# An attention and expert kernel on eight cores: output weights loaded between the experts' weights, modulation matmuls moved to the end of setup, spare matmuls added at the high scores, low normalisations divided anew

## The chip, the cores and the metric

The kernel runs on all 8 NeuronCores of one Trainium2 chip. Each core holds one of eight sequences of 256 tokens by 128 channels and computes it alone; nothing is exchanged. The metric is device time in microseconds of the slowest core, as the median of several executions. One more execution was profiled; its rows come from the slowest of its cores, core 5, unless another core is named.

## The reference

Two layers follow one another, each of them attention and then a mixture of experts, around a residual x. Six vectors per layer (two shifts, two scales, two gates) come from a conditioning vector.

```python
mod = (silu(c) @ wmod).reshape(8, 6, 1, -1)          # sa, ca, ga, sb, cb, gb
g = (2 * (g >= 0) - 1) * maximum(abs(g), 0.25)       # for ga and gb
x = x + ga * attn(layernorm(x) * (1 + ca) + sa)
x = x + gb * experts(layernorm(x) * (1 + cb) + sb)

# attention of layer 0: 16 heads of 64, 256 tokens
q, k = rope(q), rope(k)
scores = q @ k.T / 8
kerple = -softplus(log_p) * log1p(softplus(log_a) * abs(i - j))
refined = gelu(concat_heads(scores, kerple) @ w1 + b1) @ w2 + b2   # over the heads of one (i, j)
weights = softmax(causal(scores + kerple + refined))
out = (weights @ v) @ w_o
```

Layer 0's experts are 8 (hidden 352, gated by silu, top 2), layer 1's attention has 16 heads of 8 with 4 key groups, and layer 1's experts are 4 layers of 4 (hidden 512, gelu, top 2).

## The kernel before, in words

Each engine has its own instruction list, written out by hand, and semaphores tie the lists together. TensorE (PE) multiplies in float32; every matmul of the source shows as two or more passes in the trace (x2, x4). A list is executed in order, so a wait holds up all that stands behind it on that engine. SyncE (SP) issues nearly all DMAs from one list.

**Setup** (about 0 to 23 us). Tokens are normalised, the shift and scale of layer 0's attention come from `setup.pe(pe, 0)` (three matmuls with one moving column each, line 1318), then queries and keys are projected quad by quad (four heads; `pe_project`, L451), turned by VectorE and GpSimd (`dve_rope` L464, `pool_rope` L472), and the scores of the low half of the tokens are taken (`pe_score(pe, 0, g)`, L496; ScalarE copies them out in `act_scores`, L514). Six spare matmuls on a zero tile (`keep_warm`, L133) close it.

**Low steps.** `STEPS` lists runs of eight query rows ("units"). The first six steps hold the 16 units of the low half of the tokens, the following 16 steps one unit each of the high half. A step transposes scores (`pe_transpose`, L561), ScalarE and VectorE copy the two halves (`act_ta` L571, `dve_tb` L576), PE runs the small network (`pe_hidden` L589, gelu on ScalarE L597, `pe_logits` L605), and VectorE adds the bias and takes the row maximum (`dve_logits` L619). Among the low steps stand the projections left over and the values (`pe_values` L527, ScalarE copies L532); `v_done` counts these.

**High scores.** `pe_score(pe, 1, g)` writes PSUM banks 0 to 3 and 4 to 7 by turns; ScalarE and VectorE copy (`act_scores`, `dve_scores` L520, counted in `s_act` and `s_dve`). ScalarE also takes the exponentials of the low half (`act_exps` L635; its table of functions is loaded ahead of the first), and VectorE and GpSimd share the multiplication by the inverse sums: `by_pool(g)` says how many of a group's four units GpSimd takes.

**High steps.** Sixteen steps, one unit each, in which `at` counts from 0. Among them: the low half's probabilities are turned (`pe_turn` L674), the modulation matmuls of parts 1 and 2 stand at `at` 1 and 3 (`setup.pe`, L1318: three and six matmuls of one column), their results are scaled and made gates by VectorE at `at` 0, 2 and 4 (`dve_scales` L1331, `dve_gates` L1342 to L1347), and at `at` 8 (`EARLY_AT`) follow the low half's heads (`pe_heads` L712, copied by `dve_heads` L718), their output projection (`pe_out` L726, which waits for the DMA of `w_o`), the residual (`dve_x` L732) and the mean of the next normalisation (L157).

**Places and the DMA order.** The modulation weights and the tables of distances lie in the place of the experts' weights (`e0_place`), so SP waits for all three parts of the modulation (`setup.done`) before it loads layer 0's experts, in four loads of two experts (L1405). `w_o` shares its tile with the value weights, so it waits for `v_done` (L1407), and it stands behind the four loads:

```python
sp.wait_ge(setup.done, len(setup.PARTS))
for i in range(E0 // 2):
    sp.dma_start(e0.w[:, 2 * i:2 * i + 2], ...).then_inc(e0.w_loaded[i], 16)
sp.wait_ge(a0.v_done, 2 * HALVES)
sp.dma_start(a0.w_o, d["w_o0"]).then_inc(a0.o_loaded, 16)
```

**The tail.** The rest of the high half, the experts of layer 0, attention 1 and the sixteen experts of layer 1 follow, from about 95 us to the end.

Of the kernel before, what the change touches and what calls it, by code (L numbers as in the profile page):

```python
# [296 lines left out]
class Attention0:  # L297
# [352 lines left out]
    def by_pool(self, g):  # L650
        return 2 if g < GROUPS // 2 else int(g in self.POOL_GROUPS)

# [623 lines left out]
class Setup:  # L1276


    def __init__(self, k):
# [5 lines left out]

        self.ps = (k.bank[7], k.bank[3], k.bank[3])
        self.w_loaded = [k.sem(f"wmod_loaded{l}") for l in range(3)]
# [24 lines left out]
    def pe(self, pe, part):  # L1312
        l, first, last = self.PARTS[part]
        pe.wait_ge(self.silu_ready, 1)
        pe.wait_ge(self.w_loaded[part], 16)
        since(pe, self.copied, part)
        for n in range(3 * first, 3 * last):
            mm = pe.matmul(self.ps[part][:, n:n + 1], self.wmod[:, l, n, :], self.silu[:, l:l + 1], start=True, stop=True)  # L1318
        mm.then_inc(self.done, 1)
# [6 lines left out]
    def dve_scales(self, dve, part):  # L1326

        l, first, last = self.PARTS[part]
        cols = slice(3 * first, 3 * last)
        dve.wait_ge(self.done, part + 1)  # L1330
        dve.tensor_copy(self.k.mod[:, l, cols], self.ps[part][:, cols]).then_inc(self.copied, 1)  # L1331
# [18 lines left out]
def build(nc, k):  # L1350
# [41 lines left out]
    def _(sp):  # L1392
# [9 lines left out]
        sp.dma_start(e0.w_last, d["e0_last"]).then_inc(e0.small_loaded, 16)  # L1402
        sp.wait_ge(setup.done, len(setup.PARTS))
        for i in range(E0 // 2):
            sp.dma_start(e0.w[:, 2 * i:2 * i + 2], d["e0_w"][:, 2 * i:2 * i + 2]).then_inc(e0.w_loaded[i], 16)  # L1405

        sp.wait_ge(a0.v_done, 2 * HALVES)  # L1407
        sp.dma_start(a0.w_o, d["w_o0"]).then_inc(a0.o_loaded, 16)
        sp.dma_start(a1.flat, d["a1_w"]).then_inc(a1.w_loaded, 16)
# [61 lines left out]
    def _(act):  # L1471
# [24 lines left out]
        for g in range(1, GROUPS // 2):  # L1496
            a0.act_exps(act, g)
        a0.act_ta(act, STEPS_LOW)
        for n in range(STEPS_LOW, len(STEPS)):
# [41 lines left out]
    def _(dve):  # L1541
# [29 lines left out]
        for n in range(STEPS_LOW):  # L1571
# [4 lines left out]
            if n >= 1:  # L1576
                a0.dve_logits(dve, n - 1)
        for g in range(GROUPS // 2 - 1):
            a0.dve_negate(dve, g)
# [11 lines left out]
        for n in range(STEPS_LOW, len(STEPS)):  # L1591
# [5 lines left out]
            if at == 0:  # L1597
                a0.dve_weights(dve, GROUPS // 2 - 1)
                setup.dve_gates(dve, 0)
            if at == 2:  # L1600
                setup.dve_scales(dve, 1)
                setup.dve_gates(dve, 1)
            if at == 4:
                setup.dve_scales(dve, 2)
                setup.dve_gates(dve, 2)
            if 1 <= at <= GROUPS // 2:
# [160 lines left out]
    def _(pe):  # L1767
        pe.wait_ge(dve_set, 1)
        keep_warm(pe, k, 4)
        pe.wait_ge(k.x_loaded, 16)  # L1770
# [3 lines left out]
        keep_warm(pe, k, 1)  # L1774
        norms[0].pe_var(pe, AT_A0)
        norms[1].pe_var(pe, AT_A0)
        setup.pe(pe, 0)
# [4 lines left out]
        for g in range(QUADS):  # L1782
            a0.pe_project(pe, 0, g)
            if g == 2:

                pe.wait_ge(norms[1].normed, 1)
                pe.wait_ge(setup.copied, 1)
            if g >= 2:
                a0.pe_score(pe, 0, g - 2)
        for g in range(2):  # L1790
            a0.pe_project(pe, 1, g)
            a0.pe_score(pe, 0, QUADS - 2 + g)


        keep_warm(pe, k, 6, b[3])
        a0.pe_transpose(pe, 0)
# [12 lines left out]
        for g in range(1, QUADS):  # L1809
            a0.pe_score(pe, 1, g)  # L1810

        a0.pe_transpose(pe, STEPS_LOW)
        for n in range(STEPS_LOW, len(STEPS)):
# [4 lines left out]
            if at == 1:  # L1818
                a0.pe_turn(pe, 0)
                setup.pe(pe, 1)  # L1820
            if at == 3:
                setup.pe(pe, 2)
            if at >= 1:
# [264 lines left out]
```

## Time and profile before

| what | us |
|---|---|
| three executions | 272.59, 259.87, 258.7 |
| their median | 259.87 |
| the profiled execution | 261.37 |
| its span on core 5, from first to last instruction | 258.7 |
| spans of the eight cores | 251.4 to 258.7 |

The profiled execution's time is that of its slowest core with 2.67 us around the span. Times inside rows count from the start of that core's span.

### The profile page before, as it was taken

The page shows a single profiled execution, that of the slowest core. Times are in us where ns is not written, and L with a number is a line of the kernel's source. Part 1 is how long each engine was busy: PE and PEld are TensorE (multiplying, and loading weights), DVE is VectorE, ACT ScalarE, POOL GpSimd, SP SyncE. Part 2 cuts the span into 40 slices and gives each one's busy share as a digit, 9 for nine tenths or more (in the row PEclk, how much of TensorE's full clock was granted, in tenths as well). Part 3 has the DMA queues.
Part 4 walks back from the last instruction along what each step waited for, and adds up shares of the span by engine and source line. Part 5 has one row for each costly group of instructions (what it writes and reads, how often), then busy time and mean ns, then how long its engine had stood idle before and what let it go on. Part 6 is the DMA issues. An engine that isn't in the chain of part 4 may idle for free.

```text
span 258.7 us, 5570 instructions; the slowest of 8 cores (251.4 to 258.7 us)
## 1 busy us (share of the span) xinstructions
PE 236.7 (91%) x1940; PEld 206.1 (80%) x1940; DVE 144.4 (56%) x610; ACT 127.7 (49%) x382; POOL 75.8 (29%) x135
## 2 busy tenths in 40 slices
PE   6998997499991999999999999999899999999995
PEld 5987546378761765899999997878798999999994
DVE  2476626633550268874788777598354445344532
ACT  6523357631264165920213473686454556655663
POOL 4485401310000030110301122056016654465432
PEclk9999999755698699999999999999999999999999
DMA  6769920000799000999900000000000000000000
GB/s 157 221 129 213 203 52 0 3 0 0 222 271 360 15 1 3 289 281 294 408 34 3 0 0 4 0 3 0 4 0 4 0 0 3 0 4 1 3 10 11
DMA packets 8219, 20.73 MB, mean 80 GB/s; under 512 B 1696, under 2 KB 6048, under 8 KB 7552
## 3 DMA queue, kind: packets, MB, share of 16 engines
q1 hardware_dynamic: 7328, 19.27, 26.5%
q10 hardware_dynamic: 864, 1.12, 1.5%
q8 instruction: 15, 0.25, 0.4%
q14 instruction: 12, 0.10, 0.1%
HBM read 17.37 MB, written 0.13 MB: 68 GB/s over the span
## 4 chain that ended last, share of the span: by engine, by line
PE 70%; DMA 7%; DVE 7%; ACT 7%; issue 4%; POOL 2%; SPq 1%; POOLq 0%; DVEq 0%
PE bank L1188 10%; PE bank L1214 10%; PE bank L806 7%; PE bank L589 6%; DMA w_v_o<-in_w_o 6%; PE bank L838 3%; PE bank L126 3%; ACT logits_probs L635 3%; PE bank L451 3%; PE bank L157 3%; PE bank L605 2%; PE bank L133 2%; PE bank L726 2%; PE bank L1084 2%; PE bank L1318 2%
## 5 line engine op out<-in xcount | busy, mean ns | idle before, releaser
L1198 ACT ACTIVATE scores<-bank,pars 128x128 f32<-128x128 f32 x128 | 36.5, 370 | 22.0 <-PE bank L1188 21.9
L181 POOL TENSOR_TENSOR rstd<-var_plus_eps,neg_half 128x1 f32<-128x1 f32 x16 | 8.9, 554 | 92.4 <-DVE var_plus_eps L176 92.4
L1188 PE MATMUL bank<-scores,e_w 128*128 128x128 f32 x256 | 34.6, 278 | 0.0
L1214 PE MATMUL bank<-scores,e_w 128*128 128x128 f32 x256 | 33.9, 276 | 0.0
L1188 PEld LDWEIGHTS bank<-scores,e_w 128*128 128x128 f32 x256 | 31.1, 192 | 0.5 <-POOL scores L1168 0.2
L1214 PEld LDWEIGHTS bank<-scores,e_w 128*128 128x128 f32 x256 | 31.0, 192 | 0.0
L571 ACT ACTIVATE e_w<-bank 64x256 f32<-64x256 f32 (+4 forms) x22 | 7.4, 338 | 41.0 <-PE bank L561 41.0
L589 PE MATMUL bank<-e_w,mlp_w 128*128 128x256 f32 (+4 forms) x88 | 24.4, 408 | 2.6 <-ACT e_w L571 1.2
L806 PE MATMUL bank<-qk,e_w 128*128 128x128 f32 (+1 forms) x192 | 26.0, 278 | 0.0
L806 PEld LDWEIGHTS bank<-qk,e_w 128*128 128x128 f32 (+1 forms) x192 | 22.9, 182 | 0.7 <-issue 0.3
L1237 DVE SCALAR_TENSOR_TENSOR scores<-bank,pars,scores 128x128 f32<-128x128 f32 x32 | 11.2, 350 | 21.4 <-PE bank L1214 17.6
L589 PEld LDWEIGHTS bank<-e_w,mlp_w 128*128 128x128 f32 x88 | 17.2, 229 | 7.0 <-ACT e_w L571 3.4
L815 ACT ACTIVATE rope_parts<-bank 128x256 f32<-128x256 f32 (+1 forms) x24 | 9.1, 380 | 25.3 <-PE bank L806 20.5
L1010 ACT ACTIVATE logits_probs<-logits_probs 128x128 f32<-128x128 f32 (+1 forms) x32 | 14.2, 444 | 3.7 <-DVE logits_probs L1000 3.7
L576 DVE COPY e_w<-bank 64x256 f32<-64x256 f32 (+4 forms) x22 | 8.3, 379 | 13.0 <-PE bank L561 12.6
L1026 POOL TENSOR_SCALAR logits_probs<-logits_probs 128x128 f32<-128x128 f32 (+1 forms) x9 | 7.1, 797 | 27.4 <-DVE logits_probs L1034 27.4
L647 POOL TENSOR_SCALAR logits_probs<-logits_probs,inv_row_sum 128x32 f32<-128x32 f32 (+5 forms) x10 | 6.2, 627 | 30.2 <-DVE inv_row_sum L656 30.2
L133 PE MATMUL bank<-spare 128*128 128x128 f32 x80 | 14.0, 313 | 1.0 <-DVE spare L1542 1.0
L605 PE MATMUL bank<-hidden,mlp_w 128*64 128x256 f32 (+4 forms) x88 | 13.9, 398 | 0.5 <-ACT hidden L597 0.5
L597 ACT ACTIVATE hidden<-bank,cols 128x512 f32<-128x512 f32 (+4 forms) x22 | 13.1, 596 | 2.0 <-PE bank L589 1.9
L133 PEld LDWEIGHTS bank<-spare 128*128 128x128 f32 x80 | 12.0, 221 | 1.7 <-DVE spare L1542 1.0
L635 ACT ACTIVATE logits_probs<-logits_probs,neg_row_max 128x32 f32<-128x32 f32 (+7 forms) x32 | 12.8, 402 | 0.0
(167 smaller groups left out, 482.4 us busy)
## 6 DMA issues: line engine op xcount, KB each, us to landing
e_w<-in_e_w SPq DMA_DIRECT2D x4, 2048.0 KB, 20.1
e_w<-in_e_w SPq DMA_DIRECT2D x4, 960.0 KB, 12.3
e_w<-kerple_shifted SPq DMA_DIRECT2D x2, 1024.0 KB, 14.2
a_w<-in_a_w SPq DMA_DIRECT2D x1, 1041.0 KB, 17.9
e_w<-in_w_qk SPq DMA_DIRECT2D x4, 256.0 KB, 7.2
e_w<-kerple_shifted SPq DMA_DIRECT2D x2, 256.0 KB, 5.1
w_v_o<-in_w_v SPq DMA_DIRECT2D x1, 512.0 KB, 8.4
w_v_o<-in_w_o SPq DMA_DIRECT2D x1, 512.0 KB, 15.9
```

The lines of the kernel that those rows point to most:

```text
L133: pe.matmul((k.spare_ps if bank is None else bank)[:, 0:P], k.spare, k.spare, start=True, stop=True)
L589: mm = pe.matmul(side_by_side(self.hid_ps[n % 2][:, a * w:a * w + w], STEPS[n]), weights, step_columns(values, STEPS[n]), start=True, stop ...
L597: act.activation(self.hid[:, n % 2, 0:2 * w], self.hid_ps[n % 2][:, 0:2 * w], ACT.Gelu, bias=self.cols[:, 3:4])\
L605: mm = pe.matmul(self.step_ps(n)[64 * half:64 * half + 64, 0:w], self.w2, self.hid[:, n % 2, half * w:half * w + w], start=False, stop=Tru ...
L635: op = act.activation(self.probs[:, cols], self.probs[:, cols], ACT.Exp, bias=self.neg[:, u:u + 1], accum_out=self.tot[:, u:u + 1])
L806: mm = pe.matmul(self.up_place(h, u)[:, j, a, :], self.w[:, e, c0:c0 + n], self.xe[:, e, :], start=True, stop=True)
L815: act.activation(self.tanh[0:self.rows(u), at % 2], self.up_place(h, u)[:, :, 0, :], ACT.Tanh, scale=0.5)\
L1010: op = act.activation(self.probs[:, at % self.SLOTS, cols], self.masked[:, at % self.MASKED, cols], ACT.Exp, scale=-1.0, bias=self.low[:, ...
L1188: mm = pe.matmul(self.h_ps[g % self.UPS][:, P * fc:P * fc + P], self.w[:, i // HALVES, e, P * fc:P * fc + P], self.xe[:, g % self.XS, :], ...
L1198: op = act.activation(self.hid[:, g % self.HS, fc, :], self.h_ps[g % self.UPS][:, P * fc:P * fc + P], ACT.Gelu, bias=self.par(i // HALVES, ...
L1214: mm = pe.matmul(self.y_ps[g % 2][:, 0:P], self.w[:, i // HALVES, e, F1 + P * fc:F1 + P * fc + P], self.hid[:, g % self.HS, fc, :], start= ...
L1237: dve.scalar_tensor_tensor(self.tw[:, e, :], self.y_ps[g % 2][:, 0:P], self.par(i // HALVES, 2 * E1 + e), self.comb[:, i % HALVES, e, :], ...
```

## The change

It has eight edits. (1) `w_o` is loaded after the second of the four loads of experts' weights, and the wait on `v_done` goes with it; SP also waits for the two tables (`tabs`), since the experts' weights now overwrite the distances earlier. (2) The matmuls of modulation parts 1 and 2 move from the high steps to the end of setup, in place of the six spare matmuls; part 2 gets other columns of bank 3, so that its wait on the copy goes. (3) Their scales and gates move to the low steps, at `n` 2, 3 and 4. (4) The low scores come one place later in PE's list, so that a projection stands ahead of each. (5) Six spare matmuls stand ahead of the first high transposition, behind a wait for four of VectorE's copies. (6) ScalarE calls Gelu once on a spare cell after the low exponentials, ahead of the first `act_ta` of the high half. (7) GpSimd takes three, not two, of the four units of a low group. (8) The spares at the start are six, not four, and one more stands between the two variances.

```diff
     def by_pool(self, g):
-        return 2 if g < GROUPS // 2 else int(g in self.POOL_GROUPS)
+        return 3 if g < GROUPS // 2 else int(g in self.POOL_GROUPS)
...
-        self.ps = (k.bank[7], k.bank[3], k.bank[3])
+        self.ps = (k.bank[7], k.bank[3], k.bank[3][:, 8:])
...
         pe.wait_ge(self.w_loaded[part], 16)
-        since(pe, self.copied, part)
...
-        dve.wait_ge(self.done, part + 1)
+        dve.wait_ge(self.done, part + 1 if part == 0 else len(self.PARTS))
...
         sp.wait_ge(setup.done, len(setup.PARTS))
+        sp.wait_ge(a0.tabs, 2)
         for i in range(E0 // 2):
             sp.dma_start(e0.w[:, 2 * i:2 * i + 2], d["e0_w"][:, 2 * i:2 * i + 2]).then_inc(e0.w_loaded[i], 16)
-
-        sp.wait_ge(a0.v_done, 2 * HALVES)
-        sp.dma_start(a0.w_o, d["w_o0"]).then_inc(a0.o_loaded, 16)
+            if i == 1:
+                sp.wait_ge(a0.v_done, 2 * HALVES)
+                sp.dma_start(a0.w_o, d["w_o0"]).then_inc(a0.o_loaded, 16)
+
...
         for g in range(1, GROUPS // 2):
             a0.act_exps(act, g)
+        setup.act_table(act, ACT.Gelu)
         a0.act_ta(act, STEPS_LOW)
...
             if n >= 1:
                 a0.dve_logits(dve, n - 1)
+            if n == 2:
+                setup.dve_gates(dve, 0)
+                setup.dve_scales(dve, 1)
+            if n == 3:
+                setup.dve_gates(dve, 1)
+                setup.dve_scales(dve, 2)
+            if n == 4:
+                setup.dve_gates(dve, 2)
...
                 a0.dve_weights(dve, GROUPS // 2 - 1)
-                setup.dve_gates(dve, 0)
-            if at == 2:
-                setup.dve_scales(dve, 1)
-                setup.dve_gates(dve, 1)
-            if at == 4:
-                setup.dve_scales(dve, 2)
-                setup.dve_gates(dve, 2)
...
-        keep_warm(pe, k, 4)
+        keep_warm(pe, k, 6)
...
         norms[0].pe_var(pe, AT_A0)
+        keep_warm(pe, k, 1)
         norms[1].pe_var(pe, AT_A0)
...
-            if g >= 2:
-                a0.pe_score(pe, 0, g - 2)
+            if g >= 3:
+                a0.pe_score(pe, 0, g - 3)
         for g in range(2):
             a0.pe_project(pe, 1, g)
-            a0.pe_score(pe, 0, QUADS - 2 + g)
-
-
-        keep_warm(pe, k, 6, b[3])
+            a0.pe_score(pe, 0, QUADS - 3 + g)
+        a0.pe_score(pe, 0, QUADS - 1)
+        setup.pe(pe, 1)
+        setup.pe(pe, 2)
         a0.pe_transpose(pe, 0)
...
+        pe.wait_ge(a0.s_dve, 4)
+        keep_warm(pe, k, 6, b[0])
         a0.pe_transpose(pe, STEPS_LOW)
...
                 a0.pe_turn(pe, 0)
-                setup.pe(pe, 1)
-            if at == 3:
-                setup.pe(pe, 2)
```

## Rows read from the trace of the kernel before

**Rows 1.** Page, part 2: granted clock of TensorE, tenths, 40 equal slices.

```profile
PEclk9999999755698699999999999999999999999999
```

**Rows 2.** Chain that ended last, in order of time: start, us, what.

```profile
61.01 2.66 PE bank L1318 x12
...
67.05 15.91 DMA w_v_o<-in_w_o
...
119.36 1.79 PE bank L726 x16
121.60 0.48 PE bank L157 x2
```

**Rows 3.** Timeline, high steps: start, us, engine, line, operation [idle before <- releaser].

```profile
48.80 1.41 PE L589 MATMUL bank<-e_w,mlp_w 128*128 128x160 f32 x4 [0.76 <-ACT e_w L571]
51.13 1.41 PE L589 MATMUL bank<-e_w,mlp_w 128*128 128x160 f32 x4 [0.47 <-ACT e_w L571]
55.76 1.44 PE L589 MATMUL bank<-e_w,mlp_w 128*128 128x160 f32 x4
...
73.71 1.00 PE L589 MATMUL bank<-e_w,mlp_w 128*128 128x224 f32 x4
75.20 1.92 PE L712 MATMUL bank<-scores,v 128*64 128x128 f32 x32
...
83.01 3.78 PE L726 MATMUL bank<-qk,w_v_o 128*128 128x128 f32 x16 [5.88 <-DMA w_v_o<-in_w_o]
87.82 1.61 PE L589 MATMUL bank<-e_w,mlp_w 128*128 128x224 f32 x4
```

**Rows 4.** Timeline, high scores, PE and ACT.

```profile
47.57 0.47 PE L561 MATMUL bank<-cols,scores 128*128 128x128 f32 x2 [2.08 <-issue]
48.42 0.28 ACT L571 ACTIVATE e_w<-bank 64x160 f32<-64x160 f32 x1
51.01 1.28 ACT L597 ACT_TABLE_LOAD   x1
```

**Rows 5.** Page, part 6: DMA issues, count, KB each, us to landing.

```profile
e_w<-in_e_w SPq DMA_DIRECT2D x4, 960.0 KB, 12.3
```

**Rows 6.** Windows of core 5: stretch, length, busy of five engines, clock, DMA, GB/s.

```profile
34.00:36.00 2.00, 2.00 (x8) 1.11 (x8) 0.94 (x7) 0.84 (x3) 0.00 (x0) 1.00 0.08 25
```

**Rows 7.** Timeline, end of setup, PE.

```profile
20.20 0.73 PE L496 MATMUL bank<-qk 32*128 32x128 f32 x16
20.86 1.60 PE L133 MATMUL bank<-spare 128*128 128x128 f32 x12
22.40 0.43 PE L561 MATMUL bank<-cols,scores 32*128 32x32 f32 x4
23.52 0.68 PE L589 MATMUL bank<-e_w,mlp_w 128*128 128x128 f32 x4 [0.69 <-DVE e_w L576]
```

**Rows 8.** Timeline, core 3, setup: the modulation matmuls of part 0.

```profile
5.87 0.81 PE L1318 MATMUL bank<-silu_c,e_w 128*128 128x1 f32 x6
```

**Rows 9.** Windows of core 3, PE: stretch, length, busy, granted clock, DMA, GB/s.

```profile
8.00:9.00 1.00, 1.00 (x8) 0.65 0.91 323
...
11.00:12.00 1.00, 1.00 (x8) 0.65 0.68 264
```

**Rows 10.** Timeline of VectorE: a wait in the low steps; one gate instruction.

```profile
36.65 0.06 DVE L618 MEMSET wait_cell<- 128x1 f32 x1 [0.95 <-PE bank L605]
...
59.05 0.15 DVE L1342 SCALAR_TENSOR_TENSOR gate_magnitude<-mod 128x1 f32<-128x1 f32 x1
```

**Rows 11.** Timeline of POOL: two units of a low group.

```profile
47.65 1.10 POOL L647 TENSOR_SCALAR logits_probs<-logits_probs,inv_row_sum 128x96 f32<-128x96 f32 x2 [0.88 <-DVE inv_row_sum L656]
```

**Rows 12.** Timeline of core 4's PE, high steps at the full clock.

```profile
64.68 0.82 PE L589 MATMUL bank<-e_w,mlp_w 128*128 128x192 f32 x4
...
66.65 0.89 PE L589 MATMUL bank<-e_w,mlp_w 128*128 128x192 f32 x4 [0.37 <-issue]
...
69.97 0.99 PE L589 MATMUL bank<-e_w,mlp_w 128*128 128x224 f32 x4
```

## The prediction

> **What bounds the kernel now.** I read the page first, part 2. PE is busy nearly everywhere, so only places where it waits or runs slowly have something to give. The reader is to see the clock: it falls to about half from the eighth of the 40 slices (each 6.47 us) to the eleventh and again around the fourteenth [rows 1]. Next comes the chain of waits, between those slices. It goes from the twelve single-column modulation passes at 61 us over SP's queue to the DMA of `w_o`, which takes 15.91 us to land because it stands behind four loads of experts, and from there to the output projection [rows 2]. Last comes the timeline there. PE begins the low half's heads at 75.20, is done at 77.1, and stands 5.88 us until `w_o` lands; the projection then takes 3.78 us [rows 3], where the same sixteen passes take 1.79 us at the full clock [rows 2]. So two things bound the stretch from 48.8 to 87.8 us: a transfer that is asked for late, and a clock at half. Everything behind 88 us is PE-dense and unchanged by the edits; what is won before it is won at the end.
>
> **The change, part by part.** The sums are made against the profiled execution, 261.37 us: core 5's span of 258.7 and 2.67 around it. The median of the runs shown is 259.87, 0.6% less, and I scale by that at the end.
>
> *High steps up to at 8: -6.7 us.* Now they take from 48.80 to 73.71, that is 24.9 us [rows 3]. At the full clock, core 4 shows 1.97 us from one step to the next, and 3.32 us for the two after it [rows 12]. At half clock core 5 shows 2.33 us for the first step and 4.63 for the second [rows 3]; the second has six single-column passes in it, which go away (2.66/12, or 0.22 us each [rows 2], so 1.3), leaving 3.3. Whether the clock falls is the main question. In the kernel before PE stood 2.08 us, did one transposition of 0.47, and stood until 48.80 [rows 3, 4], and the clock fell. After the change PE has six spare matmuls there (twelve passes, 1.60 us at the full clock [rows 7]), but a new wait follows them: the table of Gelu, 1.28 us [rows 4], and one call on a spare cell (an estimate of 0.2 from the 0.28 of a small copy [rows 4]) now stand between the last exponential and `act_ta`, which `pe_hidden` waits for. ScalarE is what ends last there: its copy begins at 48.42, while PE's transposition, begun at 47.57, is ready at 48.04 [rows 4]. So PE stands some 2.4 us between its transposition and the first high step, about as long as the gap after which the clock fell. I take it that it falls again, but returns after about 10 us, as the modulation matmuls no longer stand in the steps: three steps at half, 2.33 + 3.3 + 3.3, and five at full, 3 x 1.97 + 3.32, together 18.2 instead of 24.9. Bounds: 14.7 if it never falls (1.55 for the first step, by core 4's later steps, five of 1.97, 3.32) and 22.3 if it is at half for 20 us.
>
> *The table ahead of `act_ta`: +1.5.* ScalarE's list is in order, so the high steps begin 1.28 + 0.2 later. The same load stood at 51.01, behind the second copy [rows 4], where PE's first hidden layers covered it; what goes there was mostly off the path, so I count nothing back. Bounds 0 and +1.5. The Trainium skill ("ScalarE: Activation LUTs", Rules for kernel authors) says to budget about 2.7 us for each switch of tables; the row measures 1.28 us, and the measurement decides [rows 4]. By 2.7 the time would come out 1.4 us higher.
>
> *From at 8 to the next hidden layer: -7.7, and -0.6.* Now 73.71 to 87.82, 14.1 us [rows 3]. With `w_o` there, heads begin 1.49 us after the hidden layer and take 1.92 [rows 3]; VectorE's second copy holds PE perhaps 0.3 (estimate, from its copies of 512 columns); the projection at full clock and the residual up to the mean take 121.60 - 119.36 = 2.24 [rows 2], and the hidden layer follows within 0.5 of that. Sum 6.4, so 7.7 less. That layer then takes 1.00 instead of 1.61 [rows 3]. Is `w_o` there? SP sends two loads of 960 KB ahead of it and then waits for `v_done`, which PE reaches ahead of its high scores, so before the 47.57 of the transposition behind them [rows 4], shifted by 1.3 + 1.5 as below. The DMA engines are idle from 34 us [rows 6], and such a load lands in 12.3 us in the median, beside three others [rows 5]. So `w_o` lands before 63, over 10 us ahead of its use near 75. The other experts' loads hide likewise.
>
> *End of setup: +1.3.* Eighteen single-column passes replace twelve spares. Core 3 shows 0.81 us for six, 0.135 each [rows 8]: 2.4 against 1.60 [rows 7], +0.8. The last score waits for ScalarE's copy of the one before it and comes last in PE's list, so one score, 0.73 [rows 7], joins the path. Against that stands the 0.69 us that the first hidden layer waits for VectorE today [rows 7], of which I count 0.2 as cover. Bounds +0.3 and +2.
>
> *The clock in the low steps: +1.5.* Single-column passes seem poor at keeping the clock. In core 3 six of them near 6 us, with waits around, came before a fall inside the ninth microsecond, and the clock rose inside the twelfth [rows 8, 9]: 3.4 us at half. The new end of setup has eighteen and two waits where spares stood. A like spell in the dense low steps, where work takes about 1.7 times as long at half (3.3 against 1.97 for a step), would lose 3.4 x (1 - 1/1.7) = 1.4, say 1.5. Bounds 0 and +4.
>
> *At nothing.* Sixteen gate and scale instructions at about 0.15 us enter the low steps, at most six in one, 0.9 us; VectorE waits 0.95 us for PE in these [rows 10]. Without that cover each step would grow by up to 0.9. GpSimd's third unit costs it 0.55 us [rows 11] in a stretch where it waits; VectorE gets 0.2 to 0.3 back per group, behind ScalarE's chain. The longer warm-up at the start adds up to 0.3 or brings the clock back earlier for up to 0.6.
>
> Sum: -6.7 + 1.5 - 7.7 - 0.6 + 1.3 + 1.5 = -10.7, so 250.7 against 261.37, and 249.3 against the median.
>
> **Rivals.** *The clock holds at the high scores.* For it: the twelve spare passes fill most of the 2.08 us gap. Against it: the new wait behind them. Time: high steps 14.7 instead of 18.2, so 245.8; with the low steps' spell gone as well, 244.3.
>
> *The clock falls for long.* For it: core 5 itself shows it low over four slices [rows 1]. Against it: there the twelve passes at 61 us stood in the way. Time: 22.3 instead of 18.2, so 253.4.
>
> *`w_o` still comes late*, because something ahead in SP's list (the wait on `tabs`, the first two loads) holds it. Then the change doesn't do what it says, and the 5.9 us stall stays with about 2 us of slow projection: 257. Against it: idle DMA engines from 34 us [rows 6].
>
> *Slower: the clock goes at the end of setup and stays down.* Place: from the single-column passes at 22 us through low steps, scores and high steps. Price: about 6 us in the 16 us of low steps (their dense part by 1.7, less their waits), 4.1 in the high steps to at 8, and 1.3 per step after it (3.3 - 1.97). From 249.3 - 1.5 that is 258 at at 8; from the second slow step after it on, about 73 us, the kernel is slower than before, and with seven slow steps it stands at 267. For it: the fall in core 3's setup [rows 9]. Against it: that spell ended under dense projections, and low steps are dense too.
>
> **How the numbers follow.** Forecast 0.50, clock holds 0.25, falls for long 0.17, `w_o` late 0.03, slower 0.05. A measurement of this kernel tells about 2% from no change, here 254.7 and 265.1 us. The forecast and the first rival are faster by that but for 0.02; of the long fall I give 0.13 to faster and the rest to the same; `w_o` late is the same; of the slower case 0.02 lies within 2%. That makes 0.86, 0.11 and 0.03. The range goes from 243.5 (below it little of the first rival) to 255.5, which holds the long fall with the upper bounds of setup.
>
> **What would show it.** In the new profile, the projection should follow the heads with no wait for a DMA; `w_o` should be issued before the high scores; no single-column passes should stand behind 25 us; the first high hidden layer should begin later than 48.80, near 53; a table load should stand ahead of the first high copy; the clock should be at half for some 10 us from about there, and in some cores for a few us after setup. I am wrong if the clock holds throughout (then near 244), if the low steps lose more than 4 us, or if a DMA wait stands anywhere in the first 90 us behind x.

## The result and the profile after

The changed kernel takes 252.74 us in the median, the kernel before 259.82 in the same comparison; the ratio is 0.9736, with a 95% interval of 0.9689 to 0.9783. Medians here are of all executions; the ratios, here and below, leave out those in which the cores of one die ran at a lower clock (here one of each kernel, 271.46 and 272.59 us). The forecast was 249.3 us, with a range of 243.5 to 255.5. The profiled execution takes 253.1 us, and its span is 250.4, now on core 3. Below, rows come from core 5, as before, unless another is named.

Part 2 of the page after, the clock in 40 slices of 6.26 us (core 3): against [rows 1] the long low stretch at the high scores has become one dip, and a new dip stands in the fifth slice, at the end of setup.

```profile
PEclk9999679996899999999999999999999999999999
```

The windows of core 5 after (stretch, length, busy time of five engines, granted clock, share of DMA, GB/s) say the same: half clock for much of the first low steps and of the first high steps, and the full clock from 64 us on.

```profile
20.00:30.00 10.00, 8.65 (x58) 7.69 (x59) 4.01 (x6) 2.20 (x5) 2.51 (x4) 0.68 1.07 220
50.00:64.00 14.00, 10.77 (x48) 7.82 (x47) 4.94 (x18) 6.14 (x22) 4.46 (x9) 0.65 0.43 133
64.00:80.00 16.00, 15.44 (x125) 11.86 (x124) 8.95 (x34) 9.58 (x29) 0.00 (x0) 0.98 0.00 1
```

The timeline of PE after, end of setup, answers to [rows 7]. The last score has a new wait of 0.81 us, eighteen single-column passes take 2.17 where twelve spares took 1.60, and the first hidden layer starts at 24.74 and takes 1.20 instead of 0.68: the clock is at half.

```profile
20.79 0.73 PE L496 MATMUL bank<-qk 32*128 32x128 f32 x16 [0.81 <-ACT scores L514]
21.45 2.17 PE L1317 MATMUL bank<-silu_c,e_w 128*128 128x1 f32 x18
23.55 0.63 PE L561 MATMUL bank<-cols,scores 32*128 32x32 f32 x4
24.74 1.20 PE L589 MATMUL bank<-e_w,mlp_w 128*128 128x128 f32 x4 [0.56 <-DVE e_w L576]
```

At the high scores (answering to [rows 4]) the spares run, then the transposition, then PE stands 2.50 us. The second fence, ScalarE, shows why: the table load and its call stand ahead of the copy.

```profile
49.30 1.60 PE L133 MATMUL bank<-spare 128*128 128x128 f32 x12
51.17 0.47 PE L561 MATMUL bank<-cols,scores 128*128 128x128 f32 x2 [0.27 <-issue]
54.14 1.30 PE L589 MATMUL bank<-e_w,mlp_w 128*128 128x160 f32 x4 [2.50 <-ACT e_w L571]
```

```profile
52.36 1.28 ACT L1298 ACT_TABLE_LOAD   x1
53.65 0.20 ACT L1298 ACTIVATE first_call<-first_call 128x1 f32<-128x1 f32 x1
53.76 0.28 ACT L571 ACTIVATE e_w<-bank 64x160 f32<-64x160 f32 x1
```

From at 8 on (answering to [rows 3]) the projection follows the heads without a wait and takes 2.02 us, not 3.78. SP issued `w_o` at 42.34, over 30 us ahead of its use, and core 5's list of DMA issues has it landing in 3.5 us.

```profile
72.73 0.99 PE L589 MATMUL bank<-e_w,mlp_w 128*128 128x224 f32 x4
73.56 0.36 PE L561 MATMUL bank<-cols,scores 128*128 128x128 f32 x2
73.84 0.55 PE L605 MATMUL bank<-hidden,mlp_w 128*64 128x192 f32 x4
74.22 1.92 PE L712 MATMUL bank<-scores,v 128*64 128x128 f32 x32
76.15 2.02 PE L726 MATMUL bank<-qk,w_v_o 128*128 128x128 f32 x16
```

```profile
42.34 0.33 SPq L1408 DMA_DIRECT2D w_v_o<-in_w_o  x1
```

```profile
w_v_o<-in_w_o SPq DMA_DIRECT2D x1, 512.0 KB, 3.5
```

The gates stand in the low steps now, behind a wait of VectorE for PE that is still there (answering to [rows 10]).

```profile
35.19 0.06 DVE L618 MEMSET wait_cell<- 128x1 f32 x1 [1.15 <-PE bank L605]
...
35.87 0.15 DVE L1341 SCALAR_TENSOR_TENSOR gate_magnitude<-mod 128x1 f32<-128x1 f32 x1
```

Core 3 (answering to [rows 8]) waits 2.82 us for setup's first modulation weights, so its first projection starts at 12.63 instead of core 5's 9.68.

```profile
9.61 1.41 PE L1317 MATMUL bank<-silu_c,e_w 128*128 128x1 f32 x6 [2.82 <-DMA e_w<-in_wmod]
```

One table carries the rest of the text. The stages are cut at starts of PE groups: first projection, first low hidden layer, first high hidden layer, the hidden layer of the high step with `at` = 8 ("at 8"), the next one, end of span. Each entry is the median of eight cores in the profiled execution, in us, the extremes behind it where they matter. The last column counts the cores that fall to half clock at the end of setup, and in the high scores or steps up to at 8.

| kernel | ratio (95%) | setup | low | to at 8 | at 8 to next | rest | half: setup, high |
|---|---|---|---|---|---|---|---|
| before | 1 | 13.6 | 25.3 | 21.4 (20.9-24.9) | 14.1 (10.0-16.6) | 170.4 | 0, 8 |
| after | 0.9736 (0.9689-0.9783) | 15.4 | 29.1 | 18.3 (17.0-18.6) | 6.2 | 170.1 | 8, 8 |
| e1 | 0.9713 (0.9674-0.9751) | 13.6 | 25.3 | 21.7 (20.9-25.0) | 6.2 | 170.3 | 0, 8 |
| e2 | 0.9613 (0.9581-0.9646) | 15.2 | 27.6 | 17.9 (14.5-18.7) | 6.2 | 170.0 | 8, 6 |
| e3 | 0.9655 (0.9622-0.9688) | 15.1 | 28.7 | 18.4 (16.6-18.8) | 6.2 | 170.1 | 8, 8 |
| e4 | 0.9758 (0.9717-0.9800) | 17.9 (15.4-18.5) | 27.8 (26.8-29.3) | 18.5 | 6.2 | 170.1 | 6, 8 |
| e5 | 0.9669 (0.9615-0.9724) | 14.0 | 28.8 (26.8-29.9) | 18.5 (16.6-18.6) | 6.2 | 170.0 | 7, 8 |
| e6 | 0.9714 (0.9652-0.9776) | 15.0 | 29.1 | 17.8 (14.4-19.5) | 6.2 | 170.2 | 8, 8 |
| e7 | 0.9567 (0.9520-0.9613) | 13.6 | 25.6 | 18.6 (17.5-19.7) | 6.2 | 170.2 | 0, 8 |
| e8 | 0.9411 (0.9369-0.9453) | 13.6 | 25.3 | 16.6 | 6.2 | 170.2 | 0, 0 |
| e9 | 0.9793 (0.9746-0.9840) | 13.6 | 25.3 | 16.6 | 14.8 (13.7-15.7) | 170.7 | 0, 0 |
| e10 | 0.9513 (0.9472-0.9555) | 14.6 | 28.5 | 14.3 | 6.2 | 170.0 | 8, 0 |
| e11 | 0.9456 (0.9410-0.9502) | 14.0 | 27.8 | 14.5 | 6.2 | 170.0 | 8, 0 |
| e12 | 0.9365 (0.9326-0.9405) | 13.6 | 25.5 | 15.2 | 6.2 | 170.3 | 0, 0 |

So the change wins 7.9 us from at 8 to the next layer, 3.1 in the high steps and 0.3 behind them, and gives back 1.8 in setup and 3.8 in the low steps (differences of these medians; the slowest core's are others).

### The profile page after: what moved, and what is told of

Its sections match the earlier page's. It is cut to its first block, busy times and chain, and to the rows that moved or that the text cites. A ratio compares the mean times of both kernels' runs of the same rounds, so it can differ in the third digit from the quotient of the medians.

```text
span 250.4 us, 5584 instructions; the slowest of 8 cores (247.3 to 250.4 us)
## 1 busy us (share of the span) xinstructions
PE 232.1 (93%) x1946; PEld 202.4 (81%) x1946; DVE 143.6 (57%) x606; ACT 127.8 (51%) x383; POOL 77.5 (31%) x139
## 4 chain that ended last, share of the span: by engine, by line
PE 74%; ACT 8%; DVE 7%; issue 5%; DMA 3%; POOL 1%; POOLq 0%; ACTq 0%; DVEq 0%
PE bank L1188 11%; PE bank L1214 10%; PE bank L589 8%; PE bank L806 8%; PE bank L605 4%; DMA e_w<-in_wmod 3%; PE bank L451 3%; PE bank L838 3%; PE bank L126 3%; ACT logits_probs L635 3%; PE bank L561 3%; PE bank L712 2%; PE bank L133 2%; PE bank L1084 2%; PE bank L157 2%
## 5 line engine op out<-in xcount | busy, mean ns | idle before, releaser
L1198 ACT ACTIVATE scores<-bank,pars 128x128 f32<-128x128 f32 x128 | 36.5, 370 | 21.8 <-PE bank L1188 21.7
L589 PE MATMUL bank<-e_w,mlp_w 128*128 128x256 f32 (+4 forms) x88 | 23.4, 394 | 4.2 <-ACT e_w L571 3.0
L1237 DVE SCALAR_TENSOR_TENSOR scores<-bank,pars,scores 128x128 f32<-128x128 f32 x32 | 11.2, 351 | 21.4 <-PE bank L1214 17.5
L589 PEld LDWEIGHTS bank<-e_w,mlp_w 128*128 128x128 f32 x88 | 16.0, 215 | 8.7 <-issue 4.8
L571 ACT ACTIVATE e_w<-bank 64x256 f32<-64x256 f32 (+4 forms) x22 | 7.4, 337 | 29.3 <-PE bank L561 29.3
L815 ACT ACTIVATE rope_parts<-bank 128x256 f32<-128x256 f32 (+1 forms) x24 | 9.1, 379 | 25.3 <-PE bank L806 20.5
L647 POOL TENSOR_SCALAR logits_probs<-logits_probs,inv_row_sum 128x32 f32<-128x32 f32 (+5 forms) x14 | 7.9, 579 | 30.1 <-DVE inv_row_sum L656 30.1
L133 PE MATMUL bank<-spare 128*128 128x128 f32 x86 | 15.7, 322 | 1.0 <-DVE spare L1544 1.0
L133 PEld LDWEIGHTS bank<-spare 128*128 128x128 f32 x86 | 13.4, 229 | 1.7 <-DVE spare L1544 1.0
L605 PE MATMUL bank<-hidden,mlp_w 128*64 128x256 f32 (+4 forms) x88 | 13.0, 374 | 0.5 <-ACT hidden L597 0.5
L464 DVE TENSOR_TENSOR e_w<-bank,rope 128x1024 f32<-128x1024 f32 x8 | 9.8, 1225 | 5.3 <-PE bank L451 4.9
```

What stands on the lines that cost most here:

```text
L133: pe.matmul((k.spare_ps if bank is None else bank)[:, 0:P], k.spare, k.spare, start=True, stop=True)
L464: dve.tensor_tensor(self.parts[:, g % 2], places, tables, ALU.mult).then_inc(self.rope_parts, 1)
L589: mm = pe.matmul(side_by_side(self.hid_ps[n % 2][:, a * w:a * w + w], STEPS[n]), weights, step_columns(values, STEPS[n]), start=True, stop ...
L605: mm = pe.matmul(self.step_ps(n)[64 * half:64 * half + 64, 0:w], self.w2, self.hid[:, n % 2, half * w:half * w + w], start=False, stop=Tru ...
L815: act.activation(self.tanh[0:self.rows(u), at % 2], self.up_place(h, u)[:, :, 0, :], ACT.Tanh, scale=0.5)\
L1198: op = act.activation(self.hid[:, g % self.HS, fc, :], self.h_ps[g % self.UPS][:, P * fc:P * fc + P], ACT.Gelu, bias=self.par(i // HALVES, ...
```

## The experiments

Three sets of four kernels ran, each set beside its own runs of the kernel before: e1 to e4, e5 to e8, e9 to e12. Ratios across sets compare less sharply than within one.

**e1: only the load of `w_o`, in the kernel before.** Does that alone carry the gain?

```diff
+        sp.wait_ge(a0.v_done, 2 * HALVES)
+        sp.dma_start(a0.w_o, d["w_o0"]).then_inc(a0.o_loaded, 16)
         sp.wait_ge(setup.done, len(setup.PARTS))
         for i in range(E0 // 2):
...
-        sp.wait_ge(a0.v_done, 2 * HALVES)
-        sp.dma_start(a0.w_o, d["w_o0"]).then_inc(a0.o_loaded, 16)
```

> The kernel before with one edit: the output weights are loaded as soon as the values are done, ahead of the wait for the modulation and of the four loads of experts. Modulation matmuls, spares, table and split stay as before. Theory (the late transfer was most of the gain): PE no longer stands 5.9 us ahead of the projection, which then runs at the full clock, so about 8 us less on a core like core 5 of before; the clock fall at the high scores stays with its 10 to 20 us, and the second fall, near 80 us, goes. Ratio to before 0.967 to 0.972, so at least as fast as the whole change. Rival (the gain came from the other edits, chiefly the modulation passes leaving the high steps): within 1% of before, with the wait passed on to the loads of experts.

Measured 253.04 us, as fast as the whole change. At 8 to the next layer takes 6.2 us, every other stage is that of the kernel before. The net gain is as large as that of `w_o` alone; what the other edits give and take adds up to nothing that can be measured here.

**e2: the change without the early table load.**

```diff
-        setup.act_table(act, ACT.Gelu)
         a0.act_ta(act, STEPS_LOW)
```

> The kernel after, without the early call of Gelu: the table is loaded where the first gelu of the high steps needs it. Theory (the early load delays the first high step by 1.5 us and makes the gap in which the clock falls): the first high hidden layer begins 1.5 us earlier relative to the low exponentials, the six spares now fill most of the gap, and the clock holds or falls on few cores only; ratio to before 0.955 to 0.960 if it holds. If the clock falls all the same, 0.968. Rival (the load was hidden before it was moved, and comes back between the second copy and the first gelu): 0.972 to 0.976, like the whole change, with PE waiting for the first gelu.

Measured 250.45 us. The stage that ends with the first high hidden layer falls by 1.5 us, the load's 1.28 and the call's 0.20, and in two of eight cores the clock then holds at the high scores (14.5 us to at 8); the ratio lies between the two that were expected. In the other six it still falls, with 0.99 us of idle time left behind the transposition and 0.47 behind the next. The early load covered nothing: where it stood before, PE's hidden layers hid it.

**e3: the change without its six spares at the high scores.**

```diff
-        pe.wait_ge(a0.s_dve, 4)
-        keep_warm(pe, k, 6, b[0])
         a0.pe_transpose(pe, STEPS_LOW)
```

> The kernel after, without the six spare matmuls (and their wait) ahead of the first high transposition. Theory (the spares don't help, since the clock falls anyway in the gap behind them): ratio to before like the whole change, 0.971 to 0.976, the clock falls at most 3.4 us earlier. Rival (the spares shorten the spell at half clock): 3 us slower or more, ratio 0.985.

Measured 251.45 us, not slower than with them. The ratio of 0.9655 lies below the expected 0.971 to 0.976, but the median of the eight cores' spans is 248.8 us with the spares and without. All eight cores fall either way: the spares bought nothing where they stood.

**e4: the change with six spares behind the eighteen passes.**

```diff
         setup.pe(pe, 1)
         setup.pe(pe, 2)
+        keep_warm(pe, k, 6, b[3][:, 2 * P:])
         a0.pe_transpose(pe, 0)
```

> The kernel after, with the six spare matmuls of the end of setup put back behind the eighteen single-column passes (another part of bank 3). Theory (the clock falls at the end of setup because the spares were replaced by single-column passes): the spell of 6.8 us at half near 22 to 34 us goes on most cores, the low steps take 26.8 us instead of about 29 from their first hidden layer to the first high one, and 1.6 us are paid for the spares: about 1 us less than the whole change, ratio 0.968 to 0.972. Rival (the clock falls because of the waits of the moved low scores): the spell stays and the spares cost 1.6 us, ratio 0.979.

Measured 254.34 us: the theory's "most cores" failed, as six of eight still fall. Four cores have low steps of 26.8 us. Two of these keep the clock at the end of setup, as core 3's timeline (first fence) shows; in the other two it falls for 3.4 us inside the row of passes, the spares run at half, and setup takes 17.9 us. In five of the six the fall begins inside the row, ahead of the spares: in core 0 (second fence) at 23.4, so that the spares take 2.91 us.

```profile
19.36 2.17 PE L1317 MATMUL bank<-silu_c,e_w 128*128 128x1 f32 x18
21.39 1.58 PE L133 MATMUL bank<-spare 128*128 128x128 f32 x12
...
23.91 0.68 PE L589 MATMUL bank<-e_w,mlp_w 128*128 128x128 f32 x4 [0.56 <-DVE e_w L576]
```

```profile
21.82 2.58 PE L1317 MATMUL bank<-silu_c,e_w 128*128 128x1 f32 x18
24.26 2.91 PE L133 MATMUL bank<-spare 128*128 128x128 f32 x12
```

The 26.8 us are 25.3 plus the table's 1.5: without the half clock the low steps cost nothing else. Spares behind the passes come too late.

**e5: the change with the low scores in their old order**, so without the 0.81 us wait.

```diff
-            if g >= 3:
-                a0.pe_score(pe, 0, g - 3)
+            if g >= 2:
+                a0.pe_score(pe, 0, g - 2)
...
-            a0.pe_score(pe, 0, QUADS - 3 + g)
-        a0.pe_score(pe, 0, QUADS - 1)
+            a0.pe_score(pe, 0, QUADS - 2 + g)
```

> The changed kernel with the low scores back in the order of the kernel before (each quad's score one projection earlier), so that the last score ahead of the 18 modulation passes no longer waits 0.81 us for the exponentials. Theory A (the row of 18 single-column passes, 2.17 us, is what the clock falls after): the spell of half clock from 21.5 to 27 us stays in all cores, the six low steps keep 28.6 to 29.7 us, ratio 0.973 +- 0.004. Rival B (the 0.81 us wait ahead of them is what lets it fall): the spell is gone, the low steps take 26.8 us (25.3 + 1.5 for the table), the time falls by 2 to 2.5 us, ratio 0.964.

Measured 251.61 us. Theory A holds for seven cores: the clock falls without the wait too, though for 3.4 us in three of them. One core keeps it, with low steps of 26.8. So the single-column passes in place of the spares are the cause. That the wait ahead lengthens the fall is not shown: without it the fall lasts 6.8 us in six cores of e11, with it 3.4 us in four of e10. Nor is the wait behind the row needed. In core 2 the clock falls at 21.67, inside the row, with no wait of more than 0.15 us between 13.9 us and the 0.65 us (from 22.72) behind the row, and in six cores of the changed kernel too the fall begins inside the row.

```profile
19.82 2.34 PE L1317 MATMUL bank<-silu_c,e_w 128*128 128x1 f32 x18
22.09 0.63 PE L561 MATMUL bank<-cols,scores 32*128 32x32 f32 x4
23.38 1.19 PE L589 MATMUL bank<-e_w,mlp_w 128*128 128x128 f32 x4 [0.65 <-DVE e_w L576]
```

What neither expected was that setup falls by 1.3 us in the median. The order itself costs half of that: where the clock holds until the first low hidden layer, setup takes 14.75 us with the new order (e3, core 4) and 14.04 with the old (e5, core 1), and one score is 0.73. The rest is not taken apart; in the changed kernel the clock falls ahead of that layer in all cores, in e5 in four.

**e6: the edits costed at nothing undone** (`by_pool` 2, the spares at the start as before, the gates back in the high steps; the scales stay in the low steps).

```diff
-        return 3 if g < GROUPS // 2 else int(g in self.POOL_GROUPS)
+        return 2 if g < GROUPS // 2 else int(g in self.POOL_GROUPS)
...
-        keep_warm(pe, k, 6)
+        keep_warm(pe, k, 4)
```

> The changed kernel with the edits that the prediction cost at nothing undone: 2 groups of the low normalisations on GpSimd instead of 3 each, 4 spare matmuls at the start and none between the variances, and the gates back in the high steps. Theory: they are worth nothing, ratio 0.9736 +- 0.004, no stage of the table moves by more than 0.3 us. Rival: the low steps are held by VectorE's normalisations, so they grow by 0.5 to 1 us, ratio 0.977; or the spares at the start cost setup what they take (3 x 0.27 us), ratio 0.970.

Measured 252.24 us, 0.9714. The low steps are 29.1 us with and without: nothing, as costed. The stage medians in front of and behind them moved by 0.4 and 0.6; the falls of the clock differ there from core to core (3.4 to 17.1 us at the high scores). So the bound of 0.3 was too tight. The edits were undone together, and what each is worth alone is not shown.

**e7: `w_o` early, and the modulation in the idle time at the high scores**, not at the end of setup. SP's wait on `tabs`, PSUM places and the waits of `dve_scales` are those of the change.

```diff
+        pe.wait_ge(a0.s_dve, 4)
+        setup.pe(pe, 1)
+        setup.pe(pe, 2)
         a0.pe_transpose(pe, STEPS_LOW)
...
-                setup.pe(pe, 1)
-            if at == 3:
-                setup.pe(pe, 2)
```

> The kernel before with the output weights loaded early (as in e1) and the 18 modulation passes taken out of the high steps and put into the 2 us in which TensorE has nothing to do behind the last high score; setup, the table and the low steps are those of the kernel before. Theory: setup 13.6, low steps 25.3, at 8 to the next hidden layer 6.2, as in e1, and the stretch from the first high step to at 8 falls from 20.9 to 24.9 us to the 18.3 to 18.6 us of the changed kernel (the passes cost nothing in the gap); time 246 to 247 us, ratio 0.948 +- 0.006. Rival (clock): passes of one column in the gap leave the clock down for longer, 13.7 us or more as in half of the cores of e1, the stretch stays at 20 us or more, ratio 0.960 to 0.970.

Measured 248.86 us. In the median the high steps take 18.6 us, near the 18.3 of the change, while setup stays where it was and the low steps take a little more (25.6 us). But three cores have 13.7 us at half, and steps of 19.6 us, so it lies between theory and rival: eighteen passes of one column fill the time, and do not hold the clock. In five cores it falls inside the row, before the idle time of 0.62 us behind the transposition; core 0's row, with the fall at 47.14, takes 2.82 us instead of 2.17.

```profile
45.82 2.82 PE L1317 MATMUL bank<-silu_c,e_w 128*128 128x1 f32 x18 [0.41 <-DVE scores L520]
```

**e8: `w_o` early, the modulation left in the high steps, and twelve spares in the idle time around the first of them.**

```diff
+        pe.wait_ge(a0.s_dve, 4)
+        keep_warm(pe, k, 7, b[0])
         a0.pe_transpose(pe, STEPS_LOW)
+        keep_warm(pe, k, 3, b[0])
...
                 a0.pe_transpose(pe, n + 1)
+            if at == 0:
+                keep_warm(pe, k, 2, b[0])
```

> The kernel before with the output weights loaded early (as in e1), the modulation passes left in the high steps, and 12 spare 128-column matmuls in the idle time of TensorE around the first high steps: 7 behind the last score, 3 behind the first transposition, 2 behind the second. Theory (the clock falls after the idle 2 us and 0.8 us there, and work of many columns in them holds it): no spell of half clock in most cores, the stretch from the first high step to at 8 takes 16 to 17 us instead of 20.9 to 24.9, time 245 to 247 us, ratio 0.945 +- 0.006. Rival (spares don't hold it, as the six in the changed kernel didn't): spells of 6.8 us or more in all cores, stretch at 18.5 us or more, ratio 0.957 to 0.975.

Measured 244.73 us. The granted clock is 1.000 in all eight cores over the whole span of the profiled execution. The timeline of core 4 shows no wait of more than 0.15 us between the spares and the second hidden layer, and the first hidden layers at 0.78 and 0.77 us, not 1.41 [rows 3].

```profile
45.09 1.83 PE L133 MATMUL bank<-spare 128*128 128x128 f32 x14
47.03 0.47 PE L561 MATMUL bank<-cols,scores 128*128 128x128 f32 x2
47.44 0.94 PE L133 MATMUL bank<-spare 128*128 128x128 f32 x6
48.27 0.78 PE L589 MATMUL bank<-e_w,mlp_w 128*128 128x160 f32 x4
48.88 0.45 PE L561 MATMUL bank<-cols,scores 128*128 128x128 f32 x2
49.26 0.71 PE L133 MATMUL bank<-spare 128*128 128x128 f32 x4
49.81 0.77 PE L589 MATMUL bank<-e_w,mlp_w 128*128 128x160 f32 x4
```

The eighteen passes that had seemed worth moving cost 0.73 and 1.50 us here, at the full clock. What followed the idle 2.08, 0.76 and 0.47 us [rows 3, 4] cost more than they did: in the median 21.7 us to at 8 in e1, 16.6 here. The Trainium skill ("TensorE: Matmul & The Clock Gate", A second HAM failure mode: psum-queue depth-cycling) describes a bf16 kernel whose short idle times between groups of matmuls made the clock go to and fro between its levels. The trace agrees in so far as the granted clock of the whole span, 0.958 to 0.979 in the cores of e1, is 1.000 with such times filled.

**e9: the twelve spares alone, `w_o` where it was.** The edit is that of e8 without e1's.

> The kernel before with the 12 spare matmuls of e8 around the first high steps and nothing else; the output weights are still queued behind the second modulation part. Theory A (two chains end at the projection at step 8: the dense steps, which the clock sets, and modulation, release and load of the output weights; with the clock held the first takes 16.6 us, but the second, whose passes end 8.5 us after the first high step in e8 instead of 14.9, still lands its 512 KB some 8 us late): at 8 to the next hidden layer stays at 13 to 15 us, ratio 0.980 +- 0.006. Rival B (the gains of clock and weights add up): e8 over e1, 0.9411 / 0.9713 = 0.969. Rival C (the load takes back everything): 1.0.

Measured 254.90 us, 0.9793: theory A; the interval, 1.6% to 2.5% faster, holds neither B nor C. The clock now holds up to at 8, and the projection stands 7.51 us for `w_o`, longer than the 5.88 of [rows 3], and the clock falls in that wait (3.78 us for the projection).

```profile
67.52 1.92 PE L712 MATMUL bank<-scores,v 128*64 128x128 f32 x32
76.95 3.78 PE L726 MATMUL bank<-qk,w_v_o 128*128 128x128 f32 x16 [7.51 <-DMA w_v_o<-in_w_o]
```

Alone the two cures are worth 2.9% and 2.1%, together 5.9%: two chains meet at the projection, and each cure leaves the other chain.

**e10: the whole change, with spares behind the first high transposition too.**

```diff
         keep_warm(pe, k, 6, b[0])
         a0.pe_transpose(pe, STEPS_LOW)
+        keep_warm(pe, k, 9, b[0])
...
+            if at == 0:
+                keep_warm(pe, k, 2, b[0])
```

> The whole change with 11 spare matmuls more at the high scores: its 6 ahead of the first high transposition, 9 behind it (2.4 us, against the 2.5 us idle while ScalarE loads its table and copies), 2 behind the second. Theory (its own 6 spares end before the idle 2.5 us that lets the clock fall, so they stand in the wrong place): no spell at the high scores in most cores, first high step to at 8 14.5 us instead of 18.3 to 18.6, setup and low steps as in the changed kernel, time 248.8 us, ratio 0.957 +- 0.006. Rival (the clock is already lost by the spell at the end of setup or by the exponentials, spares come too late): spells of 6.8 us or more stay, ratio 0.968 or more.

Measured 247.34 us. No core falls at the high scores, and to at 8 takes 14.3 us. The change's six spares stood ahead of the transposition and were not enough; with the 2.50 us of idle time behind it filled as well, and 0.47 us behind the next, the clock holds, as core 0 shows. Whether the six are needed beside these was not tried.

```profile
51.47 0.47 PE L561 MATMUL bank<-cols,scores 128*128 128x128 f32 x2 [0.26 <-issue]
51.87 2.28 PE L133 MATMUL bank<-spare 128*128 128x128 f32 x18
54.45 0.78 PE L589 MATMUL bank<-e_w,mlp_w 128*128 128x160 f32 x4 [0.30 <-issue]
```

**e11: the change with its costs mended**: old order (e5), no early table (e2), spares as in e8; the modulation stays at the end of setup.

> The change without its two costs that the runs named, and with spares where they hold: the low scores in the old order (e5), no early table load (e2), 7, 3 and 2 spare matmuls around the first high steps (as in e8); the modulation stays at the end of setup. Theory: high steps to at 8 14.5 us without a spell; setup 13.3 to 14.5; the low steps keep 1.5 to 3.2 us of half clock behind the single-column passes; time 246.5 us, ratio 0.947 +- 0.006, not under e8: moving the passes to the end of setup pays nothing over leaving them where they were. Rival (with the table gone the spell there goes too): low steps 25.3 us, ratio 0.934.

Measured 245.90 us, 0.9456. The passes have left the high steps (14.5 us, not 16.6), but setup is 0.4 and the low steps are 2.5 us longer than in e8. All eight cores still fall at the end of setup. So moving the passes there pays nothing over leaving them.

**e12: the nine modulation matmuls laid between eight spares in the same idle time**, with `w_o` early.

```diff
+        pe.wait_ge(a0.s_dve, 4)
+        keep_warm(pe, k, 2, b[0])
+        setup.pe(pe, 1, 0, 2)
+        keep_warm(pe, k, 2, b[0])
+        setup.pe(pe, 1, 2, 3)
+        setup.pe(pe, 2, 0, 1)
+        keep_warm(pe, k, 2, b[0])
         a0.pe_transpose(pe, STEPS_LOW)
+        setup.pe(pe, 2, 1, 2)
+        keep_warm(pe, k, 1, b[0])
+        setup.pe(pe, 2, 2, 3)
...
+            if at == 0:
+                keep_warm(pe, k, 1, b[0])
+                setup.pe(pe, 2, 3, 6)
```

(The two numbers are the columns of the part that are taken.)

> The kernel before with the output weights early, and the 9 modulation matmuls taken out of the high steps and laid between 8 spare matmuls in the idle time around the first high steps (6 spares and 4 modulation matmuls behind the last score, 2 and 1 behind the first transposition, 3 and 1 behind the second): e7's place with the 128-column work of e8 between. Theory (the passes are harmless where matmuls of many columns stand between them): no spell in most cores, first high step to at 8 15.0 to 15.5 us, time 243.5 us, ratio 0.936 +- 0.005, below e8. Rival (8 spares between 9 single-column matmuls are too thin): spells of 3.4 to 10.2 us in most cores, the stretch at 16.5 us or more, ratio 0.945 or more.

Measured 243.42 us, 0.9365, the fastest of all, with no core at half in the profiled execution (but for the last microsecond of the span); its interval overlaps e8's, but to at 8 it takes 15.2 us in every core against 16.6. The same single-column matmuls that lose the clock in one row (e7) are harmless between spares, as the timeline of core 6 shows. e12 also fills the idle times behind the transpositions, which e7 leaves; that these are not the difference is seen where e7's clock falls before them.

```profile
45.98 0.71 PE L133 MATMUL bank<-spare 128*128 128x128 f32 x4
46.53 0.50 PE L1317 MATMUL bank<-silu_c,e_w 128*128 128x1 f32 x4
46.89 0.69 PE L133 MATMUL bank<-spare 128*128 128x128 f32 x4
47.42 0.50 PE L1317 MATMUL bank<-silu_c,e_w 128*128 128x1 f32 x4
47.79 0.69 PE L133 MATMUL bank<-spare 128*128 128x128 f32 x4
48.31 0.45 PE L561 MATMUL bank<-cols,scores 128*128 128x128 f32 x2
...
49.38 0.79 PE L589 MATMUL bank<-e_w,mlp_w 128*128 128x160 f32 x4
```

## Why the prediction was right, and where its terms were not

The direction held, and so did the late transfer, the table's wait and the fall of the clock as what the time would turn on. One term, the clock in the low steps, was too small, and one reason, that for the shorter fall in the high steps, was borne out only in part. The time came out 3.4 us above the forecast, inside the range. Core 5, on which the sum was made, went from 258.7 to 249.0: -9.7 against -10.7. Its terms:

- *High steps, -6.7:* measured 72.73 - 54.14 = 18.59 instead of 24.9, -6.3. The clock fell behind the table's wait, for about 10 us in seven cores, as forecast. That the idle time behind the transpositions is the place is shown by e10; the table is only a part of it, as six cores fall without it (e2). The size was in part luck. The forecast had the fall end after 10 us because the passes leave the steps, but in the kernel before four of the eight cores already had 10.2 us with the passes in the steps, one 13.7 and three 20.5, core 5 among these. The longest falls are gone; the median core won 3.1 us, not 6.7.
- *Table, +1.5:* shown by e2 (1.5 less in the stage that ends there) and by e4 (26.8).
- *At 8, -7.7 and -0.6:* measured 6.21 us, -7.9, and 0.8 less behind it. e1 shows the cause alone.
- *End of setup, +1.3:* the first low hidden layer begins 1.2 us later (24.74 against 23.52). Of its parts, the passes take 0.4 (e5's setup of 14.04 us in core 1 against 13.6; +0.8 less 0.2 of cover was forecast) and the new order 0.7, the one score that was forecast. What was not in the sum is 0.3 of a clock that falls before this stage ends (15.07 us in core 5 against 14.75 without the fall), and the first projection comes 0.2 earlier.
- *Clock in the low steps, +1.5:* the term that was too small. It was sized by core 3's fall of 3.4 us in the kernel before; after the change the fall at the end of setup lasts 6.8 us in all eight cores. Core 5's low steps grew by 4.1, which less the table's 1.5 is 2.6. Its upper bound of 4 held.
- *At nothing:* so it was in the low steps (e6), and in the time within what e6 can tell (0.9714 and 0.9736, with overlapping intervals).

The other 2.4 us of the 3.4 are not terms of the sum. Core 5 is no longer the slowest: core 3's late weights make its span 1.4 us longer. The wait is of a kind that the kernel before has as well (0.70 us in core 6), so its size may be this execution's, which no run isolates; in the executions of 252.32 and 252.37 us the slowest core took 250.3 and 250.0 us. A sum made on one core misses that the time is that of the slowest of eight. And the scaling to the median took 1.4 us off, where the profiled execution after lies only 0.4 above its median.

Two of the signs that I named as wrong did come, and neither overturned the forecast: a DMA wait in the first 90 us behind x (core 3's), and low steps that grew by over 4 us, if the table's share is counted in. Of the rivals, the slower one had its place right, the end of setup, but there the clock rose again under the dense low steps; `w_o` was on time. *The clock holds* needed more than the change: without the table's wait it happened in two cores (e2), with spares behind the transposition in all (e10).

What the forecast did not see is that what its edits win in the high steps they lose again in setup and the low steps (3.1 us against 1.8 and 3.8 in the medians). It read the stretch of half clock there as a matter of passes standing in the steps. e8 shows that filling the idle time is worth more (16.6 us with the passes still in) than moving them (18.3).

## What to carry to other kernels

Load first what the next projection waits for: here one DMA put ahead of four others gave as much as the whole change. Where matmuls are dense but for a few waits of half a microsecond to two, look at the clock behind those waits before moving work, and fill them, behind the transposition as well as ahead of it, with matmuls of many columns (in e2, with spares ahead of it only, six cores of eight still fell); work of one column was harmless between these (e12), and not in a long row (e5, e7). When two chains end at the same instruction, cure both before judging either: here 2.9% and 2.1% alone were 5.9% together.

## What was not expected of the hardware

- A row of eighteen single-column passes, 2.17 us in which PE is never idle, is followed by half clock in eight cores of eight (after), in six of them before the row has ended; spares of 128 columns in the same place by none (before, e1, e8).
- All eight cores can hold the full clock together for a whole span of 243 us (1.000 in each, e8, profiled execution; 0.991 to 0.993 in one or two cores of each of the three others), where each core of the kernel before lost it for 10 us or more.
- Waits beside a single-column row are not needed for it to lose the clock (e5, core 2); what in the row does it is not settled. Four passes between four of 128 columns were harmless (e12), and so were twelve in a row, 1.50 us, amid the dense high steps (e8); eighteen at the end of setup were not (e5), nor eighteen in the idle time (e7). The row's length was not varied apart from what stands around it.
